# Attention and mixture-of-experts layer: order of the loads, row maxima, conversions and statistics in the prologue

### What is the reference?

```python
B, S, D = x.shape                      # 8, 512, 128
a = layernorm(x)
q = einsum('bsd,dhk->bshk', a, Wq) + bq            # k, v alike
attn = softmax(einsum('bqhk,bshk->bhqs', q, k) / sqrt(64))
y = a + einsum('bqhk,hkd->bqd', einsum('bhqs,bshk->bqhk', attn, v), Wo) + bo
x = x + postnorm(y) * gamma + beta
f = layernorm(x)
coef = route(f, router_w, e_bias)      # sigmoid, best 4 of 8 groups, best 8 experts, normalised, * 2.5
h = silu(f @ Wg) * (f @ Wu) * coef
out = x + h @ Wd + (silu(f @ SWg) * (f @ SWu)) @ SWd
```

### What does the change do?

The loads of the V and output weights stay in step -3, and the other late loads go one step later, behind the stack transfers of pair 1. The statistics move out of slot 1 of step -3. GpSimd takes the reciprocal deviations of the later tiles before it waits for the late loads. In the steps below 0, the row maximum of quarter 3 stands ahead of the low part of Q. ScalarE converts the V and output weights in slot 1 of step -1 instead of slot 2 of step -2. The turn of the router weights, their parts and the bias product each go some slots later.

```diff
--- before.py
+++ after.py
@@ -344,10 +344,12 @@
             vector(bk_c, bk, in_qk)
             sp.dma_start(xn[:, QT:, :], xv[:, QT:, :]).then_inc(in_x, 16)
 
-            def load_rest():
+            def load_vo():
                 sp.dma_start(raw_v, Wv.rearrange("d h k -> d (h k)")).then_inc(in_vo, 16)
                 sp.dma_start(raw_o.rearrange("p (n c) -> p n c", n=HP),
                              Wo.rearrange("h k d -> (h k) d").rearrange("(n p) d -> p n d", p=P)).then_inc(in_vo, 16)
+
+            def load_rest():
                 vector(bv_c, bv, in_rest)
                 for dst, src in ((gamma_b, gamma), (beta_b, beta), (bo_b, bo), (ebias_b, e_bias)):
                     sp.dma_start(dst, src.partition_broadcast(P)).then_inc(in_rest, 16)
@@ -394,7 +396,9 @@
                             sp.dma_start(high, a).then_inc(stacked[odd], 16)
                             sp.dma_start(low[:, Q1:K1 + 1:2, :], a[:, ZQH:ZKH + 1, :]).then_inc(stacked[odd], 16)
 
-                if isinstance(p, int) and p == -3:
+                if p == -3:
+                    load_vo()
+                if p == -2:
                     load_rest()
                 turn(p, u)
                 w = p + 2
@@ -468,11 +472,11 @@
 
             deviations(slice(0, QT), A_VAR0)
 
+            deviations(slice(QT, NT), A_VAR1)
+
             pool.wait_ge(in_rest, 6 * 16)
             for n in range(HP):
                 pool.tensor_copy(bv_rows[:, n, :], bv_c[:, n:n + 1].broadcast_to([P, P])).then_inc(bv_spread, 1)
-
-            deviations(slice(QT, NT), A_VAR1)
 
             def route(m, r, k):
 
@@ -601,12 +605,12 @@
 
             def rest_of_a(p, s):
 
-                if (p, s) == (-2, 2):
+                if (p, s) == (-1, 1):
                     act.wait_ge(in_vo, 2 * 16)
                     step(nc.scalar.activation(wv_hi, raw_v.rearrange("p (n c) -> p n c", n=HP), ACT.Copy))
                     step(nc.scalar.activation(wo_hi, raw_o.rearrange("p (n c) -> p n c", n=HP), ACT.Copy))
                     assert n_act[0] == ACT_VO
-                if (p, s) == (-1, 3):
+                if (p, s) == (0, 1):
                     act.wait_ge(router_t, 1)
                     step(nc.scalar.activation(router_hi, ps8[3][:, 0:E], ACT.Copy))
                     assert n_act[0] == ACT_REST
@@ -839,11 +843,11 @@
                     assert n_step[0] == V_READY, n_step[0]
                 if (p, s) == (-1, 3):
                     weights_lo(wo_lo, wo_hi, raw_o)
-                if (p, s) == (0, 0):
+                if (p, s) == (0, 2):
                     dve.wait_ge(act_step, ACT_REST)
                     step_no_wait(nc.vector.tensor_tensor(router_lo, ps8[3][:, 0:E], router_hi, ALU.subtract))
                     assert n_step[0] == ROUTER_READY, n_step[0]
-                if (p, s) == (0, 2):
+                if (p, s) == (0, 3):
                     dve.wait_ge(bias_done, 1)
                     step_no_wait(nc.vector.tensor_tensor(attn_bias, ps8[3][:, 0:D], bo_b, ALU.add))
                     assert n_step[0] == A_DONE, n_step[0]
@@ -1015,6 +1019,8 @@
                 for s in slots:
                     if s == 0:
                         row_max(p + 1, u + 1, 2)
+                        if isinstance(p, int) and p < 0:
+                            row_max(p + 1, u + 1, 3)
                         if valid(p, -4):
                             _, b = batch_of(u, batch, -4)
                             dve.wait_ge(y_ps, p - 4 + 1)
@@ -1023,7 +1029,8 @@
                             nc.vector.tensor_tensor(dst, ps_turn.rearrange("p (t d) -> p t d", t=QT), dst,
                                                     ALU.add).then_inc(y_added, 1)
                         low(0)
-                        row_max(p + 1, u + 1, 3)
+                        if not isinstance(p, int) or p >= 0:
+                            row_max(p + 1, u + 1, 3)
                     if s == 1:
                         normalise(0)
                     if s == 2:
@@ -1112,11 +1119,11 @@
 
             def rest_of_a(p, s):
 
-                if (p, s) == (-1, 2):
+                if (p, s) == (0, 1):
                     pe.wait_ge(in_rest, 6 * 16)
                     pe.wait_ge(max_done, 3)
                     nc.tensor.transpose(ps8[3][:, 0:E], router_raw[0:E, :], ident[0:E, 0:E]).then_inc(router_t, 1)
-                if (p, s) == (0, 1):
+                if (p, s) == (0, 3):
                     pe.wait_ge(dve_step, ROUTER_READY)
                     pe.wait_ge(bv_spread, HP)
                     for n in range(HP):
@@ -1388,7 +1395,7 @@
 
 
 
-STATS_AT = {(-3, 1): (QT, 12), (-3, 2): (12, 16), (-3, 3): (16, 20), (-2, 0): (20, 26), (-2, 1): (26, NT)}
+STATS_AT = {(-3, 2): (QT, 14), (-3, 3): (14, 20), (-2, 0): (20, 26), (-2, 1): (26, NT)}
 TURN_AT = {(n + n // 2 + 1, 0): n for n in range(1, B)}
 NORM_AT = {(n + n // 2, 3): (n, range(QT)) for n in range(1, B)}
 
```

### What did one profiled run look like?

One profiled execution on the slowest core, in us unless ns is written; L12 is line 12 of the kernel. 1 busy time (PEld: TensorE's weight loads), 2 busy tenths in 40 slices (PEclk: granted clock), 3 DMA queues, 4 the chain that ended last, 5 costly groups with the idle time before them and its releaser, 6 DMA issues. The chain is left out here.

```text
span 1326.5 us, 35334 instructions
## 1 busy us (share of the span) xinstructions
PE 1239.5 (93%) x12473; PEld 685.7 (52%) x12473; DVE 1090.9 (82%) x1898; ACT 886.2 (67%) x1588; POOL 997.1 (75%) x1193
## 2 busy tenths in 40 slices
PE   3899999999999999999997789999999999989998
PEld 0466666666666666666554444444444443434443
DVE  6688888888888888888988668787877788787875
ACT  4588877777777777777775465655656665657554
POOL 1788888888888888888886566767676776767665
PEclk9999999999999999999998989999999999999999
DMA  6345565565665556565532343435343434444342
GB/s 179 90 102 110 105 111 109 103 116 114 116 108 109 109 104 118 112 117 104 117 83 45 71 142 115 142 102 157 111 128 121 143 113 127 129 123 135 109 156 89
DMA packets 186843, 152.36 MB, mean 115 GB/s; under 512 B 104720, under 2 KB 143952, under 8 KB 186704
## 3 DMA queue, kind: packets, MB, share of 16 engines
q1 hardware_dynamic: 186704, 150.50, 47.0%
HBM read 80.16 MB, written 3.15 MB: 63 GB/s over the span
## 5 line engine op out<-in xcount | busy, mean ns | idle before, releaser
L1098 PE MATMUL bank<-arena 128*128 128x65 f16 (+5 forms) x12344 | 1228.5, 264 | 72.4 <-DVE arena L1068 19.4
L1098 PEld LDWEIGHTS bank<-arena 128*128 128x128 f16 (+3 forms) x12344 | 670.3, 98 | 619.2 <-issue 108.0
L520 POOL TENSOR_TENSOR arena<-arena 128x512 f16<-128x512 f32 x512 | 546.0, 1093 | 107.2 <-ACT arena L674 106.8
L556 POOL TENSOR_TENSOR arena<-arena 128x256 f16<-128x256 f32 x528 | 345.4, 682 | 161.2 <-ACT arena L735 156.3
L674 ACT ACTIVATE arena<-bank 128x512 f32<-128x512 f32 x512 | 291.5, 594 | 125.9 <-PE bank L1098 109.9
L986 DVE TENSOR_REDUCE arena<-bank 128x2 f32<-128x1024 f32 x256 | 311.8, 1219 | 49.7 <-PE bank L1098 49.6
L735 ACT ACTIVATE arena<-arena 128x512 f16<-128x512 f32 x264 | 164.4, 623 | 166.6 <-DVE arena L1068 165.6
L1068 DVE TENSOR_TENSOR arena<-arena,bank 128x512 f32<-128x512 f32 x264 | 181.7, 688 | 59.7 <-ACT bank L730 36.8
L1060 DVE TENSOR_TENSOR arena<-arena,bank 128x512 f32<-128x512 f32 x256 | 174.8, 683 | 50.1 <-PE bank L1098 21.2
L730 ACT ACTIVATE bank<-bank 128x512 f32<-128x512 f32 x264 | 153.2, 580 | 44.2 <-PE bank L1098 43.5
L995 DVE SCALAR_TENSOR_TENSOR arena<-bank,arena 128x512 f16<-128x512 f32 x128 | 95.5, 746 | 25.7 <-ACT arena L664 25.7
(11 more groups left out here) (101 smaller groups left out, 385.6 us busy)
## 6 DMA issues: line engine op xcount, KB each, us to landing
arena<-coef_rows SPq DMA_DIRECT2D x512, 128.0 KB, 2.9
arena<-arena SPq DMA_DIRECT2D x256, 128.0 KB, 2.4
arena<-arena SPq DMA_DIRECT2D x64, 256.0 KB, 3.1
arena<-in_L_attn_x SPq DMA_DIRECT2D x9, 256.0 KB, 4.1
arena<-in_L_ffn_Wg SPq DMA_DIRECT2D x32, 64.0 KB, 2.3
arena<-in_L_ffn_Wu SPq DMA_DIRECT2D x32, 64.0 KB, 2.2
arena<-in_L_ffn_Wd SPq DMA_DIRECT2D x32, 64.0 KB, 2.1
arena<-arena SPq DMA_TRANSPOSE x128, 3.5
```

What stands on the lines that cost most here:

```text
L520: last = pool.tensor_tensor(num_lo[:, u % 2, s, h, :], num[:, u % 2, s, h, :], num_hi[:, u % 2, s, h, :, 1], ALU.subtract)
L556: last = pool.tensor_tensor(hid_lo[:, r, at], hid[:, r, at], hid_hi[:, r, at], ALU.subtract)
L1098: return nc.tensor.matmul(out_, lhsT, rhs, start=start, stop=stop, skip_group_check=True)
```

### What were the times without the change?

| what | value |
|---|---|
| median of 3 runs | 1325.71 us (1323.05 to 1326.19) |
| profiled execution, its own time | 1328.22 us |
| its span in the profile | 1326.5 us |
| TensorE busy | 1239.5 us (93%) |
| VectorE busy | 1090.9 us (82%) |
| GpSimd busy | 997.1 us (75%) |
| ScalarE busy | 886.2 us (67%) |
| mean granted TensorE clock | 0.992 |
| TensorE busy, 0 to 50 us | 23.9 us |
| TensorE busy, 50 to 100 us | 48.6 us |

### What was predicted before the run?

TensorE was taken to set the pace from about 60 us, a chain of first pairs before that. 5.4 us minus 1.5 to 2.9 gave 2.5 to 3.9, taken as 3.2 us: 1322.5 us, range 1319.0 to 1326.0.

### Faster or slower?

Change in run time: -0.36%.

The changed kernel took 1321.47 us in the median, the kernel before 1325.81 us measured beside it. The ratio is 0.9964, with a 95% interval of 0.9951 to 0.9977: 4.8 us less (3.0 to 6.5). The forecast was 1322.5 us.

The account below looks back on a forecast made before the run.

Parts of the forecast that it names:

- what the prologue gives up reaches the end nearly undiminished: From about 60 us TensorE, busy almost without a gap, sets the pace (93% of the span); the change acts only before.
- Statistics later: First K projection: its low part, behind 1.64 us of statistics, could start about 1.9 us earlier; about 0.9 us kept.
- The stack of pair 1 lands near 31 us: Prologue, transfers of pair 1 freed from late loads: low part ready near 25.4 us, first scores 4 to 5 us earlier.
- The late loads then stand ahead of the stack of pair 2: Prologue: stack 2 starts near 37.6 us, lands near 44 and becomes the limit; row maximum near 44.4, 5.4 us earlier.
- the feared way to the other side: New waits before pair 1's context break TensorE's early run, matmuls stay longer at slow spacing; prologue ends later, about 1328 us.
- paid back through the bias product: Bias product moves from ahead of pair 2's maxima to behind pair 0's values' projection; 1.5 to 2.9 us paid back.
- the conversions: Weight conversions on ScalarE in the prologue: said to sit in slack, together with the router turn; no size given.

### Why the prediction came near, and which of its terms were off

A lead is here how much earlier than in the kernel before the n-th matmul comes between 90 and 640 us, in one profiled execution each, less the head start of the first K projection (0.3 us in the changed kernel). The clock's first lasting rise falls differently in each execution, so differences of leads below about 1 us are not resolved.

**The main cause.** The time fell from 1325.81 to 1321.47 us (ratio 0.9964, 0.9951 to 0.9977) because the stack of Q and K parts of the second pair no longer queues behind nine late loads: TensorE's maxima of that pair start at 30.50 us instead of 35.83. Before, the low part that the stack needs was done at 26.34 us and the stack was issued from 29.33 us; now it is done at 24.72 us and the stack goes out from 24.75 us. With the late loads put back ahead of that stack, and all else changed, the lead in the stretch in which TensorE has no gaps fell from 5.9 to 2.0 us (ratio 0.9979, with an interval that meets that of the whole change, so the lead carries this). For this the order on GpSimd is needed: with only that order put back, 0.4 us of the lead was left in the profiled execution. The load order alone in the kernel before gave a ratio of 0.9988 (0.9976 to 0.9999), and with GpSimd's order beside it 0.9952 (0.9936 to 0.9969), which can't be told from the whole change.

**"From about 60 us on TensorE sets the pace, so what the prologue gives up reaches the end nearly undiminished."** Right up to 640 us: the n-th matmul comes 6.2 us earlier at every point from 90 us on (5.9 us without the head start). Less so behind it. In its trace the changed kernel spends 30.7 us instead of 20.5 us at half the granted clock between 100 and 1310 us, and the spans end 5.4 us apart.

**"Statistics later: about 0.9 us are kept."** Right within what a trace resolves. The first low part moved from 16.96 to 14.77 us (1.9 us less the head start). With the statistics alone put back the lead fell by 0.9 us, and TensorE's first long run started 1.2 us later.

**"The stack of pair 1 lands near 31 us, 4 to 5 us earlier."** A little more: 5.3 us earlier (30.50 us), and for the most part by the path named, the place in the issuing queue. The first issue moved from 29.33 to 24.75 us, 4.6 us. Of these 3.0 us are the wait behind the late loads (26.34 to 29.33 us) and 1.6 us the earlier low part, where 0.9 us had been expected. The other 0.75 us come from a shorter way from the first issue to the maxima (5.75 us instead of 6.50 us): the pieces of the stack landed in 2.4 us instead of 3.3 us. Late loads in flight beside the stack have a price of their own. With all of them issued by another engine at about their old time, the stack was issued as early as in the changed kernel, its pieces needed 4.6 us to land, and its maxima came 2.8 us later. So a second queue would not have done what the new order did.

**"The late loads then stand ahead of the stack of pair 2; it starts only 0.8 us earlier, lands near 44 us and becomes the limit, row maximum near 44.4 us."** This is the step that was off. The stack started 3.7 us earlier (34.73 instead of 38.39 us), and the row maximum at 42.57 instead of 49.84 us: 7.3 us gained where 5.4 were expected. Of the 2.9 us by which the stack beat the expected 37.6 us, 2.1 are shorter issues: all late and expert loads went out in 6.7 us (28.00 to 34.7 us), not 8.8. Their durations had been taken from rows in which they stand right behind the loads of the V and output weights on the same queue. There the issue of gamma took 2.12 us (2.13 us with the late loads put back), and 0.94 to 0.96 us in the kernels where it comes later. Issued by ScalarE at the old time, with the same weights on their way, it took 0.59 us, so it was the shared queue and not the transfers alone that made it long. Nor did the stack become the limit: TensorE ran without a gap from 37.71 to 58.2 us, and its own matmuls set the point. For the same reason the feared way to the other side, new waits that break this run, did not come.

**"1.5 to 2.9 us are paid back through the bias product."** Too much: the lead of 7.3 us at the row maximum of pair 2 became 6.2 us, so 1.1 us were paid back. The product now stands behind the point at which TensorE's clock has risen (43.71 us); before, that rise (47.96 us) fell into it. With router turn and bias product put back alone the lead was 5.8 us against 5.9: the move is nearly a swap, though there the clock rose already at 40.07 us, ahead of the product too, so this trace doesn't price the product at the slow clock. Both wrong terms went the same way. They make 6.2 us of lead where 3.2 us were forecast, and the time gained 4.8 us (3.0 to 6.5).

**What the prediction left out.** It named neither GpSimd nor the line that moves its 4.8 us of deviations ahead of its wait for the late loads. With the load order alone in the kernel before, the row maximum of pair 2 came 4.5 us early, then GpSimd's low parts, which could start only at 45.76 us, held TensorE for 2.3 us, the granted clock fell to half for 3.4 us behind that wait, and 0.4 us of lead was left. With GpSimd's order added, 3.4 us were left. The change happened to hold the line that the prediction did not look at; without it the forecast gain of 3.2 us would have met 0.4 us of lead, so that the number came near owes something to luck. The later a load comes, the more it matters which engine waits for it with other work behind the wait.

**What did nothing.** The row maximum taken ahead of the low part, and the conversions moved back, cost 0.1 us together when undone. The conversions were in front of the high part of pair 2 before (27.66 to 29.67 us), but pair 2 was not what the prologue waited for once the stack of pair 1 was early. The prediction had said as much of the conversions.

**What stays open.** The single parts undone cost 3.9 + 0.9 + 0.1 + 0.1 = 5.0 of 5.9 us, and GpSimd's order undone costs 5.5 us by itself; the parts depend on each other and can't be added up. GpSimd's order without the load order was not run; in the kernel before, GpSimd waited 2.06 us for ScalarE before its first low part (41.84 us), so by that trace it held nobody up there. How often the fall of the clock behind GpSimd's wait comes is not settled: one execution each of the two kernels that wait for GpSimd shows it, while the ratio of the changed kernel with GpSimd's order put back (0.9977, 0.9966 to 0.9988) is a loss of only 1.7 us against the whole change, with intervals that meet. Why the pieces of the stack landed in 3.3 us in the kernel before but in 4.4 us with the late loads put back is open as well.

### What carries over to other kernels?

When a load is moved later, look for every engine that waits for it, and for what stands behind that wait in its program: independent work goes ahead of the wait. When a small transfer is on the critical path, keep bulk loads from being in flight beside it; another issuing queue took away the issue time only. Issue durations read right behind large transfers on the same queue are no measure of what the same issues cost later (2.12 us against 0.94 us for the same load). And a difference of two traces below about 1 us may be the clock's first rise and not the edit; a mark ahead of that rise is the better ruler.

### What did the runs show of the hardware?

- **The clock's lasting rise came inside TensorE's first long run.** The first clock record of the trace stands at 47.96 us before and at 43.71 us after, both inside the first long run of TensorE without a gap (from 43.19 and from 37.71 us). So it is in eight of the ten traces; two hold an earlier stretch at the full level, outside such a run (14.88 to 18.29 us with GpSimd's order undone, 34.26 to 37.67 us with load order and GpSimd's order alone), and rise again at 42.19 and 44.50 us. Ahead of it, in the changed kernel, the weight loads of matmuls of 512 columns start 0.43 us apart, which is 512 columns at 1.2 GHz, although the clock column prints 1.00 there too:

```profile
39.82 0.15 PEld L1105 LDWEIGHTS bank<-arena 128*128 128x128 f16 x1 [0.28 <-issue]
40.25 0.15 PEld L1105 LDWEIGHTS bank<-arena 128*128 128x128 f16 x1 [0.28 <-issue]
```

  The Trainium skill, page "TensorE: Matmul & The Clock Gate", Part 1, says that the clock's default is the halved one and that activity releases it; the trace agrees. In the two kernels in which TensorE waited for GpSimd it fell behind that wait: with 0.36 us and 0.42 us busy of 2 us, the granted clock was 0.63 and 0.61 in the next 2 us. In the changed kernel it also fell at 644.46 us, behind 4 us with 2.42 us busy; the kernel before was busy for 2.38 of 4 us at about the same work and stayed at the full level.
- **The same GpSimd copies took 1.95 us or 3.4 us.** Eight copies of 128x128 f32 took 3.43 us in the changed kernel (34.66 to 38.09 us), where VectorE worked out the low weight parts (34.08 to 36.5 us) in the same stretch, and 1.95 us with the late loads issued by ScalarE, where VectorE was at rest then. The Trainium skill, page "SBUF — State Buffer", section "🔬 SBUF: two separate sides", says that VectorE with two SBUF inputs and a GpSimd operation that reads SBUF exclude each other from a shared port pair; by that rule, the trace agrees.
- **GpSimd's power is slow even when small.** `ALU.pow` on 128x28 took 4.80 us, on 128x4 1.03 us. That made its place in the program worth several microseconds.
- **The same issue took 0.59 to 2.13 us.** The load of gamma, broadcast to 128 partitions, held SyncE's queue for 2.12 and 2.13 us right behind the loads of the V and output weights, for 0.94 to 0.96 us where it came some 9 us behind them, and ScalarE's queue for 0.59 us with the same weights in flight.
